# First phase of a two-layer gated cross-attention and mixture-of-experts kernel: the logarithms' rows turned and stored directly behind the roots, the first router next, its counts in VectorE's ring of banks

## The chip, the cores and the metric

One Trainium2 chip, one core. The metric is the device time of one launch in microseconds (us). All engines of the core run their own programs and meet at semaphores: TensorE (PE; its weight loads are listed as PEld), VectorE (DVE), ScalarE (ACT), GpSimd (POOL), and SyncE (SP), which here only issues DMAs.

## What is computed

64 sequences of 128 tokens with 128 features (x), and for each a context of 120 rows. Two layers, each an attention over the context and a feed-forward part, all in float32. The reference, cut to its structure:

```python
x = x + tanh(g_xattn[0]) * L0_xattn(layernorm(x), ctx, ctx)   # 16 heads of 64; cosine attention, no softmax:
    # attn = (q.k) / (|q| |k| + 1e-8);  out = attn @ v;  out @ W_out + b_out
x = x + tanh(g_ffn[0]) * L0_ffn(layernorm(x))                  # one shared expert + the best 2 of 8 experts:
    # probs = sigmoid(x @ Wr.T + rb); scores, idx = top_k(probs, 2)
    # out = silu(x Wg) * (x Wu) Wd, for the shared expert and, times its score, for each chosen one
x = x + tanh(g_xattn[1]) * L1_xattn(layernorm(x), ctx, ctx)   # 16 heads of 64, causal softmax
x = x + tanh(g_ffn[1]) * L1_ffn(layernorm(x))                  # shared expert + 4 of 8 experts, chosen by groups
```

## The kernel before

The 64 sequences are worked on in G = 16 groups of NB = 4. The program is a list of sections, each a loop over stages; every engine has one function for each stage and runs them in the list's order (`SECTIONS`, lines 136 to 145). The section that the change touches is the loop of the first phase. It has 15 trips, and trip g does

`N(g+2 loads), L0B(g), L0A(g+1), F0K(g with the keys of g+1), Q(g+1), F0Y(g), W(g)`.

A section in front of it does N, L0A, KT, Q for group 0, and one behind it does L0B, F0, F0Y, W for group 15, then builds the table for the routed experts. Later sections run the experts (X) and the second layer. They are not touched.

- **N** (SP): loads x and the context of the next group (`x_in`, `c_in`) once `x_in` is free (`xb_ready`).
- **L0B**: the attention of one group, 16 blocks n of 4 heads in pairs k = n // 2. PE forms a pair's scores (lines 1776, 1777). SP loads `er` (line 546), which holds rows of logarithms of the query norms, read back from the DRAM tensor `scratch` and spread over 120 partitions, 240 KB a block; ACT applies Tanh to it with the keys' logarithms as bias (line 1009, four instructions a block). DVE multiplies it with the scores into `pT` (line 1263). PE multiplies by the values (`attention_out`, line 1757), DVE scales by `ab`, also rows of `scratch` spread over partitions (line 597), into `oT` (line 1272), and PE projects out (line 1766). `er` has a ring of 8 blocks, `ab` of 2, so the loads of block 8 and later, and of `ab` for k = 2 and later, wait for DVE.
- **L0A**: layer norm's result is turned and projected; `qT`, `v_sb` and the sums of squares are made.
- **F0K**: PE turns the tokens for the feed-forward part, turns the values into keys (8 jobs, KT_EARLY = 5 of them early), sums the squares of the heads, computes the router's logits (line 1978) and the shared expert's gate and up products (lines 1999, 2000). ACT takes a logarithm and an exponential of the norms (`log_norms`, lines 998, 1000), Silu of the gate (line 1096), Tanh of the router's logits into `gth` (line 1098). DVE: `query_norms`, the logits `lgt`, `norm_roots` (lines 1231 to 1238; its last results are `qrow`, `rkh`, `zk`), then the two products `hid` (line 1546; the trace calls the tile pT_hid). POOL scales the values `v_sb` by `rkh`, four instructions (line 796).
- **Q**: PE transposes `qrow` into a bank of DVE's ring (line 1738), DVE copies it to `qrowT` (line 1549), SP stores it to `scratch` (line 566), waits for that store, and issues the first 8 loads of `er` and 4 of `ab`. POOL adds the bias into x1 (line 808) once DVE has read the old x1.
- **F0Y**: DVE runs `router0`: `prob` (line 1491), the comparisons `cmp_a` and `cmp_b` (lines 1469, 1470), `rank`, `sel` (line 1494, which raises `route` to 7). PE does the shared expert's down product (line 2010), waits for `route` 7, and counts the tokens of each expert in bank PM (lines 2017 to 2022). DVE adds the down product to x1 into x2 (line 1554), then makes from the counts `spot`, `start_row`, four `pick`s, `picked`, `pos`, `sc` and `held` (lines 1557 to 1573, which raise `place` to 9).
- **W**: SP stores x2 when all DVE jobs are done (line 613), then, at `place`, the scores and positions; POOL scatters the rows of `xn_F0` to their experts' rows in DRAM at `place` (8 indirect DMAs, line 821) and, when they have arrived, raises `moved` (line 824). Behind that POOL has the input norms of the next group (`input_norms`, lines 758 to 777).

PSUM has three banks for ACT's jobs (PA), four for DVE's (PD, a ring: job k waits until job k - 4 is done), and one more, PM. The tables `A_JOBS`, `D_JOBS`, `M_JOBS` and `RAISED` count for each stage how often a semaphore is raised.

## Time and profile before

| | us |
|---|---|
| median of 3 runs (2663.48 to 2681.51) | 2678.9 |
| the profiled execution | 2684.04 |
| its span, first to last instruction | 2682.4 |

| engine | busy us | share of the span |
|---|---|---|
| PE | 2256.9 | 84% |
| PEld | 1851.9 | 69% |
| DVE | 1764.1 | 66% |
| ACT | 1538.7 | 57% |
| POOL | 1176.4 | 44% |

Times in rows are us from the start of the span. In a timeline row stand: start, length (of a merged run of alike instructions), engine, line, operation, output<-inputs, shapes, count, and in brackets how long the engine had been idle before it and what ended that. PEclk is the granted clock of TensorE: 1.00 is 2.4 GHz, 0.50 is 1.2 GHz. The loop of the first phase lies between about 72 and 1127 us.

### The profile page before, as it was taken

What the parts mean: (1) busy time and instruction counts of PE and PEld (TensorE: products, weight loads), DVE (VectorE), ACT (ScalarE), POOL (GpSimd) and SP (SyncE); (2) the same over time, 40 slices, a digit from 0 to 9 for tenths busy, and PEclk for the clock granted to TensorE, in tenths of its full rate; (3) what the DMA queues carried; (4) which work ended last, traced back from release to release, by engine and by line L of the source; (5) the groups of instructions that cost most, each with busy time, mean ns of one, the idle gap of its engine ahead of it and who ended that gap; (6) DMA issues with size and microseconds to landing.
All of it is one profiled execution on the core that took longest, in us unless ns stands there. A gap on an engine that the chain in (4) does not pass through costs nothing.

```text
span 2682.4 us, 59039 instructions
## 1 busy us (share of the span) xinstructions
PE 2256.9 (84%) x17770; PEld 1851.9 (69%) x17770; DVE 1764.1 (66%) x4077; ACT 1538.7 (57%) x4488; POOL 1176.4 (44%) x1375
## 2 busy tenths in 40 slices
PE   3688888888888888849995899999999999999995
PEld 2566666666666666638994777777777777777774
DVE  4577677767767777743333677777777777777773
ACT  4455556656665655613333766667666666766660
POOL 4244444444444444422224455544555544545542
PEclk9898999989989988979997899999999999999997
DMA  2643443443434333327872011101111111110121
GB/s 85 170 110 110 111 110 110 110 110 106 108 106 109 107 100 102 102 84 213 230 230 71 21 40 28 39 27 29 38 39 39 35 39 31 36 36 22 35 29 40
DMA packets 326350, 221.13 MB, mean 82 GB/s; under 512 B 31328, under 2 KB 303776, under 8 KB 326304
## 3 DMA queue, kind: packets, MB, share of 16 engines
q1 hardware_dynamic: 311936, 174.14, 24.0%
q0 software_dynamic: 14368, 46.42, 6.4%
q8 instruction: 23, 0.38, 0.1%
q14 instruction: 23, 0.19, 0.0%
HBM read 189.80 MB, written 34.22 MB: 84 GB/s over the span
## 4 chain that ended last, share of the span: by engine, by line
issue 33%; PE 31%; POOL 15%; DVE 11%; ACT 4%; DMA 3%; SPq 1%; POOLq 1%; DVEq 0%; ACTq 0%
POOL xs L821 4%; PE PD L1757 4%; PE PM L1766 4%; PE PA L1913 3%; PE PD L2038 2%; PE PA L2052 2%; POOL rst L760 2%; PE PD L2052 2%; DMA ws<-cw_rows 2%; PE PD L1787 2%; POOL er L909 2%; DVE v_sb L1206 2%; PE PD L1684 2%; DVE xn_F L1164 1%; DVE cmp_b L1470 1%
## 5 line engine op out<-in xcount | busy, mean ns | idle before, releaser
L909 POOL TENSOR_TENSOR er<-er,rrc 128x480 f32<-128x480 f32 x256 | 259.9, 1015 | 451.1 <-DVE rrc L1366 451.1
L1055 ACT ACTIVATE er<-er,nmx 128x120 f32<-128x120 f32 x1024 | 389.2, 385 | 108.6 <-DVE nmx L1314 107.9
L1009 ACT ACTIVATE er<-er,zk 120x128 f32<-120x128 f32 x1024 | 308.6, 387 | 178.1 <-DMA er<-scratch 177.7
L1757 PE MATMUL PD<-pT_hid,v_sb 120*64 120x128 f32 x3840 | 268.9, 285 | 22.5 <-ACT pT_hid L1062 16.3
L1757 PEld LDWEIGHTS PD<-pT_hid,v_sb 120*64 120x64 f32 x3840 | 213.7, 141 | 53.2 <-ACT pT_hid L1062 14.5
L1310 DVE TENSOR_TENSOR er<-PD,mask_sum 128x480 f32<-128x480 f32 x256 | 163.8, 640 | 72.8 <-PE PD L1788 71.3
L1766 PE MATMUL PM<-wout_sb,oT 128*128 128x128 f32 x1024 | 147.2, 291 | 62.6 <-DVE oT L1272 62.0
L1055 ACT ACTIVATION_READ_ACCUMULATOR er<-er,nmx 128x1 f32 x1024 | 195.9, 191 | 0.0
L1263 DVE SCALAR_TENSOR_TENSOR pT_hid<-er,PD 120x512 f32<-120x512 f32 x256 | 164.4, 683 | 39.8 <-PE PD L1777 30.5
L796 POOL TENSOR_TENSOR v_sb<-v_sb,rkh 120x1024 f32<-120x1024 f32 x64 | 122.4, 1944 | 153.7 <-DVE zk L1238 153.7
L1766 PEld LDWEIGHTS PM<-wout_sb,oT 128*128 128x128 f32 x1024 | 126.6, 196 | 78.1 <-DVE oT L1272 70.8
L1062 ACT ACTIVATE pT_hid<-PA 120x512 f32<-120x512 f32 x256 | 149.9, 587 | 47.7 <-PE PA L1913 46.2
L1787 PE MATMUL PD<-kT,qT 64*128 64x120 f32 x1024 | 160.0, 301 | 20.3 <-DVE oT L1352 18.6
L1314 DVE TENSOR_REDUCE nmx<-er 128x4 f32<-128x480 f32 x256 | 167.2, 653 | 8.8
L1787 PEld LDWEIGHTS PD<-kT,qT 64*128 64x128 f32 x1024 | 135.4, 203 | 54.2 <-issue 25.4
L1776 PE MATMUL PD<-qT,kT 64*120 64x128 f32 x1024 | 168.9, 318 | 0.7 <-ACT kT L987 0.7
L1777 PE MATMUL PD<-qT,kT 64*120 64x128 f32 x1024 | 168.9, 318 | 0.0
L1788 PE MATMUL PD<-kT,qT 64*128 64x120 f32 x1024 | 160.1, 301 | 0.0
L1776 PEld LDWEIGHTS PD<-qT,kT 64*120 64x120 f32 x1024 | 145.9, 215 | 18.8 <-issue 16.2
L1913 PE MATMUL PA<-ident,er 128*120 128x128 f32 x1024 | 158.1, 280 | 0.1
L1014 ACT ACTIVATE qT<-PA,bq_sb 128x512 f32<-128x512 f32 x128 | 88.0, 688 | 118.9 <-PE PA L1688 118.3
L1272 DVE TENSOR_TENSOR oT<-PD,ab 128x512 f32<-128x512 f32 x128 | 87.8, 686 | 95.0 <-DMA ab<-scratch 54.6
(316 smaller groups left out, 6324.4 us busy)
## 6 DMA issues: line engine op xcount, KB each, us to landing
er<-scratch SPq DMA_DIRECT2D x256, 240.0 KB, 5.6
ab<-scratch SPq DMA_DIRECT2D x256, 128.0 KB
ws<-w_all POOLq DMA_DIRECT2D x74, 384.0 KB, 3.6
ws<-cw_rows SPq DMA_DIRECT2D x64, 256.0 KB, 4.9
xs_in<-xs SPq DMA_DIRECT2D x75, 128.0 KB, 3.4
ys<-ys_sb SPq DMA_DIRECT2D x74, 128.0 KB, 2.4
x_in<-x_kept SPq DMA_DIRECT2D x17, 256.0 KB, 2.6
x_in<-x SPq DMA_DIRECT2D x16, 256.0 KB
```

Of the source, the lines that this page charges most:

```text
L909: pool.tensor_tensor(blk, blk, rrc[:, n % RING, :].unsqueeze(2).broadcast_to([128, HB, SC]), ALU.mult).then_inc(pnorm, 1)
L1009: last = nc.scalar.activation(row, row, ACT.Tanh, bias=zk[:, head:head + 1])
L1055: last = nc.scalar.activation(row, row, ACT.Exp, bias=nmx[:, n % RING, i:i + 1], scale=-1.0, accum_out=rsm[:, n % RING, i:i + 1])
L1263: nc.vector.scalar_tensor_tensor(pT[:, s % P_RING, :, :].rearrange("p h q -> p (h q)"), er[0:SC, s % RING, :], 1.0, bank(at, s_job(s))[0:S ...
L1310: nc.vector.tensor_tensor(blk, bank(at, job)[:, 0:HB * SC].rearrange("p (h k) -> p h k", h=HB), maskb[:, n * HB // H, :].unsqueeze(1).broa ...
L1314: nc.vector.tensor_reduce(nmx[:, n % RING, :], blk, AX_X, ALU.min).then_inc(rmax, 1)
L1757: last = pe.matmul(dst[64 * (i % 2):64 * (i % 2) + 64, (i // 2) * S:(i // 2 + 1) * S], v_sb[:, b, h * DH:(h + 1) * DH], pT[:, (2 * k + i % ...
L1766: last = pe.matmul(PM[:, b * D:(b + 1) * D], oT[:, k % 2, i, :], weights[:, 4 * half + i, :], start=(half == 0 and i == 0), stop=(half == ...
L1776: up = pe.matmul(even[0:SC, cols], kT[0:64, b, t, :], qT[0:64, t, b * S:(b + 1) * S], start=True, stop=True)
L1777: low = pe.matmul(odd[0:SC, cols], kT[64:128, b, t, :], qT[64:128, t, b * S:(b + 1) * S], start=True, stop=True)
L1787: up = pe.matmul(even[:, cols], qT[0:64, t, b * S:(b + 1) * S], kT[0:64, b, t, :], start=True, stop=True)
L1913: last = pe.transpose(dst[0:SC, i * S:(i + 1) * S], er[:, n % RING, i * SC:(i + 1) * SC], ident[:])
```

## The change

In the stage F0K the transposition of `qrow` and its copy move from the stage Q to directly behind the instructions that make `qrow`: on PE behind the gate and up products and ahead of the last three jobs of keys (`turn_logs`), on DVE behind `norm_roots` (`turned_logs`); they use bank PM. SP's store waits for that copy. The router's Tanh on ACT moves ahead of the fifth job of keys and of the Silus, `router0` on DVE ahead of the products `hid`. POOL's scaling of the values waits for the router's last result (`route` 7). The counts of F0Y go to a bank of DVE's ring and are its second job there, so SP's store of x2, which waits for all DVE jobs, now also waits for the update of `start_row`. `attention_out` waits for the scaled values of its own sequence, not for those of all four. The same order holds in the sections in front of and behind the loop. The diff, without the lines of the job tables' other entries and of the run lists:

```diff
-M_JOBS = {"KT": 2, "L0B": 1, "F0": 1, "F0K": 3, "F0Y": 1, "CF": 1, "C": 2, "CL": 2, "FX": 1}
+ROUTER_JOB = {"F0": 1, "F0K": 3}
+M_JOBS = {"KT": 3, "L0B": 1, "F0": 1, "F0K": 4, "CF": 1, "C": 2, "CL": 2, "FX": 1}
...
             def s_q(g, at):
-                sp.wait_ge(d_done, at("d_done", 1))
+                sp.wait_ge(m_done, at("m_done"))
                 sp.dma_start(scratch[g], qrowT[:]).then_inc(scr_written, 16)
...
             def p_f0(g, at):
+                pool.wait_ge(route, at("route", 7))
                 scale_values(at)
...
                     log_norms(at)
+                act.wait_ge(m_done, at("m_done", ROUTER_JOB[at.stage()]))
+                nc.scalar.activation(gth[:], lgt[:], ACT.Tanh, scale=0.5).then_inc(gate_ready, 1)
+                if with_kt:
                     keys(at, kt_job(at, KT_EARLY - 1), KT_EARLY - 1)
                 for half in range(2):
                     nc.scalar.activation(sg[:, half, :], bank(at, g0_job(at, half)), ACT.Silu).then_inc(a_done, 1)
-                act.wait_ge(m_done, at("m_done", M_JOBS[at.stage()]))
-                nc.scalar.activation(gth[:], lgt[:], ACT.Tanh, scale=0.5).then_inc(gate_ready, 1)
...
+            def turned_logs(at):
+
+                dve.wait_ge(m_full, at("m_full", M_JOBS[at.stage()]))
+                nc.vector.tensor_copy(qrowT[:], PM[:, 0:128]).then_inc(m_done, 1)
...
                 if with_kt:
                     norm_roots(at)
+                    turned_logs(at)
+                router0(at)
                 for half in range(2):
                     dve.wait_ge(a_done, at("a_done", g0_job(at, half) + 1))
                     nc.vector.tensor_tensor(hid[:, 0, half, :], bank(at, half), sg[:, half, :], ALU.mult).then_inc(d_done, 1)
 
-            def v_q(g, at):
-                nc.vector.tensor_copy(qrowT[:], bank(at, 0)[:, 0:128]).then_inc(d_done, 1)
-
             def v_f0y(g, at):
-                router0(at)
...
-                dve.wait_ge(m_full, at("m_full", 1))
-                nc.vector.tensor_tensor(spot[:], PM[:, 0:NB * E].rearrange("p (b e) -> p b e", b=NB),
+                counts = bank(at, 1)
+                nc.vector.tensor_tensor(spot[:], counts[:, 0:NB * E].rearrange("p (b e) -> p b e", b=NB),
                                         start_row[:].unsqueeze(1).broadcast_to([128, NB, E]), ALU.add).then_inc(place, 1)
                 dve.wait_ge(place, at("place", 1))
-                nc.vector.tensor_tensor(start_row[:], start_row[:], PM[:, NB * E:NB * E + E], ALU.add).then_inc(m_done, 1)
+                nc.vector.tensor_tensor(start_row[:], start_row[:], counts[:, NB * E:NB * E + E], ALU.add).then_inc(d_done, 1)
...
-            def t_q(g, at):
-                pe.wait_ge(nrm, at("nrm", -2))
-                pe.transpose(d_bank(at, 0)[:, 0:128], qrow[:].rearrange("p a b -> p (a b)"), ident[:]).then_inc(d_full, 1)
+                turn_logs(at)
+
+            def turn_logs(at):
+
+                pe.wait_ge(nrm, at("nrm", 5))
+                m_bank(at, M_JOBS[at.stage()] - 1)
+                pe.transpose(PM[:, 0:128], qrow[:].rearrange("p a b -> p (a b)"), ident[:]).then_inc(m_full, 1)
...
-                        pe.wait_ge(vs_ready, at("vs", 0))
+                        pe.wait_ge(vs_ready, at("vs", k // 2 + 1 - NB))
...
                 if with_kt:
+                    turn_logs(at)
                     for j in range(KT_EARLY, 2 * NB):
                         turn_keys(at, kt_job(at, j), j)
...
-                pe.wait_ge(route, at("route", 7))
-                m_bank(at)
+                pe.wait_ge(route, at("route"))
+                dst = d_bank(at, 1)
```

## Rows read from the trace of the kernel before

**Rows 1.** Page, part 1: busy time and instructions of the engines.
```profile
PE 2256.9 (84%) x17770; PEld 1851.9 (69%) x17770; DVE 1764.1 (66%) x4077; ACT 1538.7 (57%) x4488; POOL 1176.4 (44%) x1375
```

**Rows 2.** Waits, 100 to 1130 us: us in total, times, longest.
```profile
PE PM L2017 <- DVE sel L1494: 76.3, 15, 5.1
...
POOL passed L824 <- DMA xs<-xn_F,pos: 64.5, 14, 5.1
...
DVE oT L1272 <- DMA ab<-scratch: 51.1, 34, 3.9
...
PE PM L1766 <- DVE oT L1272: 42.3, 25, 3.8
...
DVE xn_L0A L1164 <- POOL rst L777: 9.7, 9, 1.5
```

**Rows 3.** Windows, two trips: length, busy by engine, PEclk, DMA share, GB/s.
```profile
353.70:422.20 68.50, 56.02 (x481) 45.48 (x481) 49.80 (x111) 41.72 (x99) 30.48 (x35) 0.95 0.40 108
...
561.10:633.30 72.20, 60.50 (x481) 48.65 (x481) 49.82 (x111) 41.73 (x99) 30.46 (x35) 0.86 0.39 102
```

**Rows 4.** Line 1549, 100 to 1130 us: count, ns min/median/max, first and last start.
```profile
L1549 DVE COPY qrowT<-PD x15: 282/284/288, 142.7 to 1117.8; 128x128 f32<-128x128 f32 x15
```

**Rows 5.** Timeline of DVE, one trip's boundary, 558 to 587 us.
```profile
558.54 0.19 DVE L1238 TENSOR_SCALAR zk<-lg 120x64 f32<-120x64 f32 x1
559.86 1.29 DVE L1546 TENSOR_TENSOR pT_hid<-PD,oT 128x512 f32<-128x512 f32 x2 [1.13 <-ACT oT L1096]
561.07 0.28 DVE L1549 COPY qrowT<-PD 128x128 f32<-128x128 f32 x1
561.27 1.42 DVE L1491 TENSOR_SCALAR prob<-gth 128x32 f32<-128x32 f32 x1
...
564.71 2.12 DVE L1470 TENSOR_TENSOR cmp_b<-prob 128x256 f32<-128x256 f32 x1
...
573.53 0.15 DVE L1573 COPY held<-start_row 128x1 f32<-128x1 f32 x1
574.15 1.28 DVE L1263 SCALAR_TENSOR_TENSOR pT_hid<-er,PD 120x512 f32<-120x512 f32 x2 [0.48 <-PE PD L1777]
...
586.72 0.69 DVE L1272 TENSOR_TENSOR oT<-PD,ab 128x512 f32<-128x512 f32 x1 [2.85 <-DMA ab<-scratch]
```

**Rows 6.** Timeline of POOL, the same boundary.
```profile
558.89 7.66 POOL L796 TENSOR_TENSOR v_sb<-v_sb,rkh 120x1024 f32<-120x1024 f32 x4 [10.32 <-DVE zk L1238]
569.29 1.27 POOL L808 TENSOR_TENSOR x<-x_in,bias_sb 128x512 f32<-128x512 f32 x1 [2.74 <-DVE x L1554]
```

**Rows 7.** Timeline of PE, the same boundary.
```profile
558.73 0.57 PE L1723 MATMUL PA<-ident,v_sb 120*128 120x120 f32 x4
...
561.40 2.05 PE L2010 MATMUL PD<-w0d_sb,pT_hid 128*128 128x128 f32 x16 [0.38 <-DVE qrowT L1549]
...
568.55 0.63 PE L2017 MATMUL PM<-sel,earlier 128*128 128x32 f32 x2 [5.09 <-DVE sel L1494]
...
572.05 0.57 PE L1776 MATMUL PD<-qT,kT 64*120 64x128 f32 x1
```

**Rows 8.** Timeline of SP's queue, the same boundary.
```profile
561.51 0.39 SPq L566 DMA_DIRECT2D scratch<-qrowT  x1
563.11 5.74 SPq L546 DMA_DIRECT2D er<-scratch  x8
...
575.30 0.41 SPq L541 DMA_DIRECT2D x_in<-x  x1
```

**Rows 9.** Timeline of DVE in the section behind the loop, POOL idle.
```profile
1171.78 0.17 DVE L1491 TENSOR_SCALAR prob<-gth 128x32 f32<-128x32 f32 x1
...
1174.15 0.18 DVE L1494 TENSOR_SCALAR sel<-rank 128x32 f32<-128x32 f32 x1
```

**Rows 10.** Timeline of ACT, the boundary of Rows 5.
```profile
559.14 1.09 ACT L1096 ACTIVATE oT<-PA 128x512 f32<-128x512 f32 x2
560.11 0.23 ACT L1098 ACTIVATE gth<-lgt 128x32 f32<-128x32 f32 x1
```

More of the change, by code:

```diff
@@ L105 @@
           "QB": 2 * (MT - QM)} | {stage: len(a) for stage, (a, d) in WOVEN.items()}
-D_JOBS = {"L0A": 2 * NB, "Q": 1, "L0B": BLK + 2 * NB, "F0": 2, "F0K": 2, "F0Y": 1, "X": 2 * X_TRIP, "XL": 1,
+D_JOBS = {"L0A": 2 * NB, "L0B": BLK + 2 * NB, "F0": 2, "F0K": 2, "F0Y": 2, "X": 2 * X_TRIP, "XL": 1,
           "QA": QM - 2, "QB": 2 * NB - QM + 2 + EARLY} | {stage: len(d) for stage, (a, d) in WOVEN.items()}
-M_JOBS = {"KT": 2, "L0B": 1, "F0": 1, "F0K": 3, "F0Y": 1, "CF": 1, "C": 2, "CL": 2, "FX": 1}
+ROUTER_JOB = {"F0": 1, "F0K": 3}
+M_JOBS = {"KT": 3, "L0B": 1, "F0": 1, "F0K": 4, "CF": 1, "C": 2, "CL": 2, "FX": 1}
 LN1 = {"stat": NB, "aggr": NB, "rstd": 2}
@@ L115 @@
     "L0B": LN1 | {"xn1": NB, "tanh": BLK, "zq_in": 16 * BLK // RING, "ab_in": 32 * NB},
-    "F0": {"gate": 1},
-    "F0Y": {"route": 7, "place": 9},
+    "F0": {"gate": 1, "route": 7},
+    "F0Y": {"place": 9},
     "W": {"moved": 1, "kept": 48, "sent": 16 * 2 * NB},
@@ L1487, in router0 @@
             def router0(at):
-                dve.wait_ge(gate_ready, at("gate"))
+                dve.wait_ge(gate_ready, at("gate", 1))
                 nc.vector.tensor_scalar(prob[:], gth[:], 0.5, 0.5, ALU.mult, ALU.add).then_inc(route, 1)
@@ L1538, in v_f0 @@
                     query_norms(at)
-                dve.wait_ge(m_full, at("m_full", M_JOBS[at.stage()]))
+                dve.wait_ge(m_full, at("m_full", ROUTER_JOB[at.stage()]))
                 nc.vector.tensor_tensor(lgt[:], PM[:, 0:NB * E].rearrange("p (b e) -> p b e", b=NB),
@@ L1543, in v_f0 @@
                     norm_roots(at)
+                    turned_logs(at)
+                router0(at)
                 for half in range(2):
@@ L1571, in v_f0y @@
                 nc.vector.tensor_scalar(sc[:], picked[:, 2:4, :], gates[:, 2:3], None, ALU.mult).then_inc(place, 1)
-                dve.wait_ge(m_done, at("m_done", 1))
+                dve.wait_ge(d_done, at("d_done", 2))
                 nc.vector.tensor_copy(held[:], start_row[:, 0:1]).then_inc(place, 1)
@@ L1629, in _ @@
             nc.vector.tensor_copy(start_row[:], first_row[:, 0:E])
-            run_stages(dve, {"N": v_n, "L0A": v_l0a, "KT": v_kt, "Q": v_q, "L0B": v_l0b, "F0": v_f0, "F0K": v_f0, "F0Y": v_f0y,
+            run_stages(dve, {"N": v_n, "L0A": v_l0a, "KT": v_kt, "L0B": v_l0b, "F0": v_f0, "F0K": v_f0, "F0Y": v_f0y,
                              "RT": v_rt, "X": v_x, "XL": v_xl, "H": v_h, "G": v_g, "QA": v_qa, "QB": v_qb, "CF": v_c, "C": v_c, "CL": v_c, "FX": v_fx})
@@ L1993, in t_f0 @@
                             turn_head_norms(at)
-                m_bank(at, M_JOBS[at.stage()] - 1)
+                m_bank(at, ROUTER_JOB[at.stage()] - 1)
                 pe.wait_ge(a_done, at("a_done", 1))
@@ L2012, in t_f0y @@
                 last.then_inc(d_full, 1)
-                pe.wait_ge(route, at("route", 7))
-                m_bank(at)
+                pe.wait_ge(route, at("route"))
+                dst = d_bank(at, 1)
                 flat_sel = sel[:].rearrange("p b e -> p (b e)")
-                pe.matmul(PM[:, 0:NB * E], earlier[:], flat_sel, start=True, stop=False, skip_group_check=True)
+                pe.matmul(dst[:, 0:NB * E], earlier[:], flat_sel, start=True, stop=False, skip_group_check=True)
                 for d in range(1, NB):
-                    pe.matmul(PM[:, d * E:NB * E], ones[:], flat_sel[:, 0:(NB - d) * E], start=False, stop=(d == NB - 1),
+                    pe.matmul(dst[:, d * E:NB * E], ones[:], flat_sel[:, 0:(NB - d) * E], start=False, stop=(d == NB - 1),
                               skip_group_check=True)
                 for b in range(NB):
-                    last = pe.matmul(PM[:, NB * E:NB * E + E], ones[:], flat_sel[:, b * E:(b + 1) * E], start=(b == 0),
+                    last = pe.matmul(dst[:, NB * E:NB * E + E], ones[:], flat_sel[:, b * E:(b + 1) * E], start=(b == 0),
                                      stop=(b == NB - 1), skip_group_check=True)
-                last.then_inc(m_full, 1)
+                last.then_inc(d_full, 1)
             def turn_rows(at, job, k):
@@ L2060, in t_xl @@
                 expert_out(at, 0, XN - 1)
-            run_stages(pe, {"L0A": t_l0a, "KT": t_kt, "F0K": t_f0, "Q": t_q, "L0B": t_l0b, "F0": t_f0, "F0Y": t_f0y, "RT": t_rt, "XF": t_xf,
+            run_stages(pe, {"L0A": t_l0a, "KT": t_kt, "F0K": t_f0, "L0B": t_l0b, "F0": t_f0, "F0Y": t_f0y, "RT": t_rt, "XF": t_xf,
                             "X": t_x, "XL": t_xl, "QA": t_qa, "QB": t_qb, "CF": t_c, "C": t_c, "CL": t_c, "FX": t_fx})
```

## The prediction

> **What bounds the kernel.** I read the page's engine table first: TensorE is busy for 84% of the span [rows 1], but an average over stages says little about one of them. So I listed the waits of the first phase. In each of the 15 trips TensorE stands for 5.1 us until DVE's `sel` is there. Later in the trip DVE waits for the `ab` rows from DRAM and TensorE waits for DVE's `oT`. In 9 trips DVE waits for POOL's input norms, and POOL has waited up to 5.1 us in each trip for its scatter to arrive [rows 2]. The trips are (1117.8 - 142.7) / 14 = 69.65 us long on average [rows 4], between 68.5 and 72.2 us in the two windows shown, the long one at the lower granted clock [rows 3].
>
> Then I read one boundary, engine by engine. DVE finishes the roots with `zk` at 558.73, stands until the Silus are there, makes the two `hid` products to 561.15, copies `qrowT` at 561.07, and only then starts the router. `prob` takes 1.42 us and `cmp_b` 2.12 [rows 5]. POOL's scaling runs from 558.89 to 566.55 [rows 6]. With POOL idle the same router runs from 1171.78 to 1174.33, 2.55 us in all, `prob` taking 0.17 [rows 9]. So the two engines exclude each other here: each of those DVE instructions waits for the scaling instruction that is running. TensorE gets its `sel` at 568.55, counts to 572.05, and forms scores. It does all of that at what I take for the low clock level: the counts take 3.50 us [rows 7]. `place` is complete when `held` ends, at 573.68, and DVE's first attention product starts at 574.15 [rows 5]. SP asks for `x_in` only at 575.30 [rows 8], since it waits for `place` first.
>
> The binding wait is then at 586.72: the third `oT` product stood for 2.85 us until its `ab` rows had landed [rows 5]. Those rows lie in the queues behind `x_in`, `c_in` and four `er` loads, and all of these are issued behind `place`. The other late chain, scatter, `moved`, input norms, also hangs on `place`. So the gain of a trip is how much earlier `place` comes, and not how much earlier the scores start.
>
> **The change, part by part** (times of the boundary above).
>
> *Transposition and store.* TensorE has ended the gate and up products at 558.73, where it took up keys [rows 7]; the transposition takes that slot and ends near 559.0 (I allow 0.3 us). DVE is free from 558.73 and copies at 559.05 instead of 561.07 [rows 5]. SP's store follows 0.44 us behind the copy and the loads 1.60 us behind the store [rows 8], so the first loads are asked for at 561.1 instead of 563.11: 2.0 us earlier. ACT could take them: its Silus end at 560.23 [rows 10] and three jobs of keys and a table load follow. This alone starts nothing on the path, because the first product waited for scores and `place`, not for `er`. The keys that come 0.3 us later on TensorE lie in its idle time before 563.1.
>
> *Gate Tanh.* It costs 0.23 us [rows 10] and pushes the Silus back by that. If it needs a table load of its own, the bound is the time in front of the Silus, 558.73 to 559.14, plus what DVE now spends on the router: hidden either way, as `hid` starts only at 561.8. Uncovered it would cost 0.23 us.
>
> *Router first, POOL held back.* With POOL idle the router takes 2.55 us [rows 9]: 559.3 to 561.85. The `hid` products (1.29 us, a PSUM input, and of the same length with POOL running [rows 5]) end at 563.05 instead of 561.15. Down product 2.05 us, to 565.15; counts 3.50 us, to 568.65 [rows 7]. Scores start there instead of at 572.05: 3.4 us earlier. If the clock stays high the counts end earlier; that doesn't move `place` in what follows.
>
> *POOL's scaling.* 7.66 us from 561.95 to 569.6, then `x1`, 1.27 us, to about 570.9 [rows 6]. The first product by the values needs the first quarter, at 563.9, so it costs nothing; without that slack each us late would stall TensorE. But now it lies beside the end of F0Y.
>
> *End of F0Y.* `spot` to the end of `held` takes from 572.16 to 573.68, of which I count 1.52 us. Unhindered, `place` would be complete at 568.75 + 1.5 = 570.2, 3.4 us earlier. The four `pick`s have two SBUF inputs each, as `cmp_a` and `cmp_b` had. The trace shows no such three-operand instruction beside a running POOL instruction, so its price is bounded: nothing, or each waits for the POOL instruction that runs. I take the second, as `cmp_b` is the nearest row [rows 5]. The first `pick` waits to 569.6, the next one for `x1` to 570.9, then two more `pick`s, the reduction, `pos`, `sc`, `held`, some 1.3 us: `place` at 572.2, 1.5 us earlier. The Trainium skill ("SBUF — State Buffer", Who interferes with whom) says that a VectorE instruction with two SBUF inputs contends with a GpSimd instruction that reads SBUF, and the one that comes second is blocked. By that rule `place` moves by 1.5 us, without it by 3.4; rows 5, 6 and 9 agree with it for the comparisons.
>
> *Counts in the ring.* The third and fourth scores wait for the update of `start_row` (about 569.1), TensorE reaches them at 570.7: covered. SP's store of x2 waits for it too, but SP issues `ab` until about 569.8: covered by 0.7 us.
>
> *What follows.* The first product starts at 572.3 instead of 574.15 (1.85 us earlier), `x_in`, the second batch of loads and the scatter 1.5 us earlier, and so the `ab` rows at 586.72. The stall grows by some 0.35 us. Sum: 14 trips by 1.5 us, 1.9 for the last boundary (behind it no `x_in` is loaded), 0.4 us behind the loop, where the router ended only 0.4 us behind the down product: 23.3 us. Against the profiled 2684.0 that is 2660.7; against the median, 5.1 us lower, 2655.6: **2656 us**.
>
> **Rivals.**
>
> *The picks are not blocked* (2 in 10). `place` comes 3.4 us earlier, so do the loads and the scatter. 14 by 3.4, 3.4 for the last boundary, 0.4: 51.4 us, 2627 us. For it: no row shows a `pick` beside POOL; against it: `cmp_a` and `cmp_b`.
>
> *The queues give part of it back* (1.5 in 10). The DMA queues are well loaded between the first loads and the stall, and the first batch now meets the store of x2 and less of a pause before the second. If half of each trip's 1.5 us is lost, 12.8 us remain: 2666 us.
>
> *The clock takes it back* (1 in 10). Slower than before. The trip of 72.2 us ran at a granted clock of 0.86, that of 68.5 us at 0.95 [rows 3]. The stall in the middle grows, while the idle time at the boundary shrinks from two gaps to one of about 2 us. If the clock fell behind the middle stall in every trip, each would be like the long one less 1.5: 70.7 against 69.65, 14 by 1.05 = 15 us more, 2694 us. It decides once more than half of the room is used: the mean trip may rise by 1.5 us of the 2.55 between mean and longest. For it: the spread of the trips; against: the boundary's idle time, where the clock also falls, gets shorter. The Trainium skill ("TensorE: Matmul & The Clock Gate", HAM oscillation) says that idle gaps between bursts of matmuls throttle the array again; which gap does it here the rows don't settle.
>
> *It doesn't do what it says* (under 1 in 20): POOL isn't idle while the router runs. Then the router takes its old 7.2 us ahead of `hid`, and TensorE starts scores 1.3 us later than before; 2695 us. Against it: the scaling waits for `route` 7, and POOL's squares were over 10.3 us before [rows 6].
>
> **How the numbers follow.** The forecast's own case has 5 in 10, 2640 to 2666; what is left, some 5 in 100, is cases I haven't named. The range reaches to the unblocked picks below, with about 5 us for the spread of the runs (the three shown lie 18 us apart), and over the partly lost gain above: 2620 to 2678. About 1%, 27 us, is what a measurement of this kernel can tell from no change, so the line is at 2652. The unblocked picks are below it, and of the forecast's case somewhat under half: faster 0.43. Slower over 2706: only the worst of the clock: 0.06. Same: 0.51.
>
> **What would show it.** `qrowT` copied some 0.3 us behind `zk`; `prob` 0.17 and `cmp_b` 0.42 us long; the counts directly behind the down product; `held` ending 13.5 us behind the end of `zk` (before: 14.95), with one or two `pick`s stretched to a us and more; the third `oT` 1.5 us earlier against `zk`, still behind a wait for `ab`. Short `pick`s would mean the first rival. A third `oT` that didn't move would mean that the loads aren't bound to `place`, and the sum would be wrong. Trips whose mean granted clock falls under 0.9 would mean the third.

## The result, and the profile after

| | before | after |
|---|---|---|
| median, us | 2679.72 (8 runs, 2663.48 to 2688.31) | 2656.44 (8 runs, 2646.50 to 2662.25) |
| the profiled execution | 2684.04 | 2662.25 |
| its span | 2682.4 | 2660.7 |
| last `zk` of the loop starts at | 1115.2 | 1094.3 |

The ratio of after to before is 0.9911, with an interval of 0.9884 to 0.9937: 23.3 us less. That is clear of the noise, and under the 1% at which the prediction had drawn its line for faster (2652 us). The last `zk` of the loop comes 20.9 us earlier, and the span is 21.7 us shorter. So nearly all of the gain is made in the first phase.

The page's engine table after, against [rows 1]. DVE has lost 45 us of busy time: `prob`, `cmp_a` and `cmp_b` together take 69 us less, and the `pick`s 21 us more:

```profile
PE 2274.0 (85%) x17770; PEld 1860.4 (70%) x17770; DVE 1719.2 (65%) x4077; ACT 1538.7 (58%) x4488; POOL 1174.0 (44%) x1375
```

The waits of the first phase after, 100 to 1130 us, against [rows 2]. Columns: us in total, times, longest.

```profile
POOL v_sb L797 <- DVE sel L1503: 200.5, 15, 13.5
...
POOL passed L825 <- DMA xs<-xn_F,pos: 66.3, 15, 5.0
...
DVE oT L1281 <- DMA ab<-scratch: 34.6, 33, 2.5
...
PE PD L2021 <- DVE pT_hid L1557: 33.9, 15, 2.8
...
PE PM L1776 <- DVE oT L1281: 25.9, 24, 2.3
...
DVE xn_L0A L1167 <- POOL rst L778: 15.3, 12, 1.9
```

TensorE's 76.3 us of waiting for `sel` are gone. In their place stands one wait for the `hid` products, 33.9 us. The middle of the trip is less starved too: `ab` 34.6 instead of 51.1 us, `oT` 25.9 instead of 42.3. At the third `oT` alone the wait for `ab` has fallen from 2.28 us a trip, in all 14 trips, to 0.66 us, in 9 of them. Here it is in the trip shown below, against 2.85 us in [rows 5]:

```profile
577.32 0.69 DVE L1281 TENSOR_TENSOR oT<-PD,ab 128x512 f32<-128x512 f32 x1 [0.29 <-DMA ab<-scratch]
```

The wait for POOL's input norms rose from 9.7 to 15.3 us: they are now nearer to being the last.

Length of the trips: the copy of `qrowT` by its line, against [rows 4], and the windows of two trips, against [rows 3].

```profile
L1252 DVE COPY qrowT<-PM x15: 290/292/292, 141.8 to 1094.8; 128x128 f32<-128x128 f32 x15
```
```profile
552.10:619.70 67.60, 56.46 (x482) 44.70 (x481) 48.60 (x110) 41.64 (x99) 30.32 (x34) 0.92 0.40 109
619.80:688.10 68.30, 59.96 (x483) 48.22 (x482) 45.49 (x110) 41.66 (x99) 30.33 (x34) 0.88 0.39 108
```

A trip is (1094.8 - 141.8) / 14 = 68.07 us, against 69.65: 1.58 us less.

One boundary after, on DVE, against [rows 5]:

```profile
551.89 0.19 DVE L1241 TENSOR_SCALAR zk<-lg 120x64 f32<-120x64 f32 x1
552.39 0.29 DVE L1252 COPY qrowT<-PM 128x128 f32<-128x128 f32 x1 [0.31 <-PE PM L1748]
552.60 0.17 DVE L1500 TENSOR_SCALAR prob<-gth 128x32 f32<-128x32 f32 x1
...
553.15 0.42 DVE L1479 TENSOR_TENSOR cmp_b<-prob 128x256 f32<-128x256 f32 x1
...
555.16 1.29 DVE L1557 TENSOR_TENSOR pT_hid<-PD,oT 128x512 f32<-128x512 f32 x2
...
560.65 0.41 DVE L1569 SCALAR_TENSOR_TENSOR pick<-rank,spot 128x32 f32<-128x32 f32 x1
560.99 1.94 DVE L1571 SCALAR_TENSOR_TENSOR pick<-rank,prob 128x32 f32<-128x32 f32 x1
562.85 1.30 DVE L1569 SCALAR_TENSOR_TENSOR pick<-rank,spot 128x32 f32<-128x32 f32 x1
564.08 0.18 DVE L1571 SCALAR_TENSOR_TENSOR pick<-rank,prob 128x32 f32<-128x32 f32 x1
...
564.82 0.14 DVE L1580 COPY held<-start_row 128x1 f32<-128x1 f32 x1
```

and on POOL and TensorE, against [rows 6] and [rows 7]:

```profile
555.40 7.48 POOL L797 TENSOR_TENSOR v_sb<-v_sb,rkh 120x1024 f32<-120x1024 f32 x4 [13.33 <-DVE sel L1503]
562.84 1.26 POOL L809 TENSOR_TENSOR x<-x_in,bias_sb 128x512 f32<-128x512 f32 x1
```
```profile
556.58 2.05 PE L2021 MATMUL PD<-w0d_sb,pT_hid 128*128 128x128 f32 x16 [2.19 <-DVE pT_hid L1557]
558.46 0.31 PE L2028 MATMUL PD<-sel,earlier 128*128 128x32 f32 x2
```

The router now runs unhindered: `prob` 0.17, `cmp_b` 0.42. The counts follow the down product without a gap. At the end of the boundary three of the four `pick`s are stretched, to 0.41, 1.94 and 1.30 us. The second ends 0.05 us behind the last scaling instruction, the third 0.05 us behind `x1`. So the price of the collision has moved, from `prob` and the comparisons ahead of the counts to the picks behind them, and shrunk.

The next boundary looks different. Here are its down product and its picks:

```profile
624.22 3.78 PE L2021 MATMUL PD<-w0d_sb,pT_hid 128*128 128x128 f32 x16 [2.19 <-DVE pT_hid L1557]
...
629.35 1.85 PE L2033 MATMUL PD<-sel,ones 128*128 128x8 f32 x8
```
```profile
631.55 0.24 DVE L1569 SCALAR_TENSOR_TENSOR pick<-rank,spot 128x32 f32<-128x32 f32 x1
631.71 0.18 DVE L1571 SCALAR_TENSOR_TENSOR pick<-rank,prob 128x32 f32<-128x32 f32 x1
...
632.66 0.14 DVE L1580 COPY held<-start_row 128x1 f32<-128x1 f32 x1
```

The down product took 3.78 us instead of 2.05: TensorE was at the low level. The counts came so late that the picks met a POOL that was nearly done. `held` ends 13.07 us behind the end of `zk` here, and 12.88 in the trip above. Two different limits lie at almost the same place. Of the 14 trips five are like this one (13.1 us, the counts are the limit) and seven have two or three stretched `pick`s (12.9 us, POOL is). In the last two the router and POOL behind it began 0.6 us later, and `place` came at 13.6 and 13.7.

### The profile page after: what moved, and what is told of

Same layout as the page of the kernel before. It is cut to its first block, busy times and chain, and to the rows that moved or that the text cites. A ratio compares the mean times of both kernels' runs of the same rounds, so it can differ in the third digit from the quotient of the medians.

```text
span 2660.7 us, 59099 instructions
## 1 busy us (share of the span) xinstructions
PE 2274.0 (85%) x17770; PEld 1860.4 (70%) x17770; DVE 1719.2 (65%) x4077; ACT 1538.7 (58%) x4488; POOL 1174.0 (44%) x1375
## 4 chain that ended last, share of the span: by engine, by line
PE 37%; issue 31%; POOL 17%; DVE 9%; DMA 3%; ACT 2%; SPq 1%; POOLq 1%; DVEq 0%; ACTq 0%
POOL xs L822 4%; PE PD L1767 4%; PE PM L1776 4%; PE PA L1923 3%; PE PD L2049 2%; POOL v_sb L797 2%; PE PA L2063 2%; POOL rst L761 2%; PE PD L2063 2%; PE PD L1797 2%; DMA ws<-cw_rows 2%; DVE v_sb L1209 2%; POOL er L910 2%; PE PD L1691 2%; PE PM L1677 2%
## 5 line engine op out<-in xcount | busy, mean ns | idle before, releaser
L1767 PE MATMUL PD<-pT_hid,v_sb 120*64 120x128 f32 x3840 | 277.8, 292 | 52.6 <-DVE pT_hid L1272 35.3
L1767 PEld LDWEIGHTS PD<-pT_hid,v_sb 120*64 120x64 f32 x3840 | 220.8, 144 | 84.0 <-DVE pT_hid L1272 33.5
L1786 PE MATMUL PD<-qT,kT 64*120 64x128 f32 x1024 | 165.3, 312 | 0.7 <-ACT kT L989 0.7
L1787 PE MATMUL PD<-qT,kT 64*120 64x128 f32 x1024 | 165.3, 312 | 0.0
L855 POOL DMA_INDIRECT ab<-ys,pos_y x136 | 130.5, 960 | 43.4 <-issue 43.4
```

The lines of the kernel that those rows point to most:

```text
L1767: last = pe.matmul(dst[64 * (i % 2):64 * (i % 2) + 64, (i // 2) * S:(i // 2 + 1) * S], v_sb[:, b, h * DH:(h + 1) * DH], pT[:, (2 * k + i % ...
L1786: up = pe.matmul(even[0:SC, cols], kT[0:64, b, t, :], qT[0:64, t, b * S:(b + 1) * S], start=True, stop=True)
L1787: low = pe.matmul(odd[0:SC, cols], kT[64:128, b, t, :], qT[64:128, t, b * S:(b + 1) * S], start=True, stop=True)
```

## The experiments

Five points of a trip are compared below, all in us behind the end of `zk`, as means over the 14 trips of the profiled execution: `place` complete (end of `held`), start of the first attention product, of the third `oT`, of the eighth `oT`, and the next `zk` (the period). The last column is the clock granted in 0 to 15, 15 to 27, 27 to 42 and 42 us to the end. Times of the launch are medians, with the ratio to before and its interval.

| kernel | place | product | 3rd oT | 8th oT | period | clock |
|---|---|---|---|---|---|---|
| before | 14.92 | 15.40 | 27.40 | 42.74 | 69.65 | .80 .90 .95 .97 |
| after | 13.08 | 13.42 | 25.26 | 40.62 | 68.07 | .77 .85 .98 .94 |
| a_no_hold | 18.21 | 18.57 | 30.58 | 46.11 | 73.11 | .71 .87 .92 .97 |
| b_store_only | 14.87 | 15.34 | 27.18 | 42.48 | 69.32 | .78 .91 .97 .98 |
| c_router_only | 12.29 | 12.59 | 27.86 | 43.22 | 70.24 | .94 .82 .89 .97 |
| d_rank_psum | 12.49 | 12.57 | 24.81 | 40.17 | 67.52 | .82 .91 .96 .95 |
| g1_dve_later | 14.47 | 14.38 | 26.76 | 41.73 | 68.71 | .89 .78 1.0 .97 |
| g2_pool_later | 13.34 | 13.65 | 25.65 | 43.28 | 70.44 | .84 .80 .92 .98 |
| g3_sp_later | 13.36 | 13.68 | 27.76 | 42.30 | 68.99 | .86 .80 .97 .98 |
| e_fill | 13.12 | 13.43 | 25.48 | 40.92 | 68.22 | .99 .94 .92 .95 |
| i_fill_keys | 13.00 | 13.31 | 25.26 | 40.56 | 67.94 | .82 .87 .97 1.0 |
| j_rank_psum_fill_keys | 12.43 | 12.58 | 24.96 | 40.25 | 67.66 | .79 .90 .96 1.0 |
| h_rank_psum_fill_both | 12.25 | 12.17 | 24.61 | 40.50 | 67.92 | 1.0 .96 .92 1.0 |
| k_rank_psum_fill5 | 12.89 | 12.98 | 25.40 | 40.88 | 67.29 | .84 .90 .94 1.0 |

### The parts of the change

**POOL not held back** (from after):

```diff
             def p_f0(g, at):
-                pool.wait_ge(route, at("route", 7))
                 scale_values(at)
```

> The changed kernel, but POOL's scaling of the values doesn't wait for the router (route 7). Theory: the router is short only because POOL is idle beside it. Then prob takes about 1.4 us and cmp_a and cmp_b about 2.1 each again (0.17, 0.42 and 0.42 with the wait), the hid products, the down product and the counts behind them come about 4.6 us later, place about 3 us later than in the changed kernel, and the trip is about 71 us instead of 68.07: near 2700 us, slower than the kernel before. Rival (the gain comes from the earlier store, the order of the router is worth little): 2656 to 2665 us.

Measured 2732.79 us (2722.77 to 2747.92), ratio 1.0208 [1.0140, 1.0277]. The comparisons of one boundary:

```profile
585.04 0.96 DVE L1499 TENSOR_SCALAR prob<-gth 128x32 f32<-128x32 f32 x1
586.04 2.07 DVE L1477 TENSOR_TENSOR cmp_a<-prob 128x256 f32<-128x256 f32 x1
588.03 2.12 DVE L1478 TENSOR_TENSOR cmp_b<-prob 128x256 f32<-128x256 f32 x1
590.18 2.00 DVE L1482 TENSOR_TENSOR cmp_b<-cmp_b,before 128x256 f32<-128x256 f32 x1
```

The four instructions take 7.15 us instead of about 1.4, and now they stand ahead of the `hid` products. `place` comes 5.1 us later than in after, and the period is 5.0 us longer; I had expected 3 us in each. The wait of one line is worth about 76 us: without it the new order is the worse one.

**Only the early store** (from after; the transposition, its copy and the counts' bank stay, and router, Tanh and POOL go back to where they were):

```diff
             def p_f0(g, at):
-                pool.wait_ge(route, at("route", 7))
...
                     turned_logs(at)
-                router0(at)
                 for half in range(2):
...
             def v_f0y(g, at):
+                router0(at)
```

> Of the change only the transposition, the copy and the store directly behind the roots, and the counts in VectorE's ring; router, its Tanh and POOL's scaling stand as before. Theory (the trip hangs on place): the first loads come 2.0 us earlier and place doesn't move, so the trip stays at 69.65 us and the kernel at 2679 us, within 5. Rival (the trip hangs on the logarithms' rows): 15 times 1.6 to 2.0 us less, 2650 to 2655 us.

Measured 2676.78 us (2658.47 to 2686.27), ratio 0.9991 [0.9955, 1.0027]. `place` stays, and the rows' earlier requests move the third `oT` by 0.2 us and the period by 0.33. In the whole time it can't be told from nothing; the interval leaves room for 12 us.

**Only the router first** (from before; the `qrowT` copy stays behind `hid`; the values' wait by sequence, not shown, comes with it):

```diff
+                act.wait_ge(m_done, at("m_done", M_JOBS[at.stage()]))
+                nc.scalar.activation(gth[:], lgt[:], ACT.Tanh, scale=0.5).then_inc(gate_ready, 1)
+                if with_kt:
                     keys(at, kt_job(at, KT_EARLY - 1), KT_EARLY - 1)
...
             def p_f0(g, at):
+                pool.wait_ge(route, at("route", 7))
...
+                router0(at)
                 for half in range(2):
...
             def v_f0y(g, at):
-                router0(at)
```

> The kernel before, but the router with its Tanh ahead of the Silus and of the hid products, POOL's scaling behind the router, and the values' wait by sequence; transposition, copy and store stay behind the hid products, the counts in the bank PM. Theory: place comes about 1.9 us earlier as in the changed kernel, but the rows' copy now stands behind the router too and comes some 2 us later than before, so the first batch of loads reaches into the second and the third oT gains less than 2.1 us: the trip 68.3 to 69.3 us, 2660 to 2675 us. If the store's place were of no weight at all: 68.07 us and 2656 us. If the rows' lateness were on the path in full: 2690 us.

Measured 2674.58 us (2660.02 to 2693.93), ratio 0.9996 [0.9959, 1.0033]. It shows what the prediction had missed. `place` comes 2.6 us earlier than before, more than in after, and yet the third `oT` starts 0.46 us later and the period is 0.6 us longer, where I had expected it shorter (68.3 to 69.3 us). The copy of one boundary, and the first `oT` behind it:

```profile
560.78 0.28 DVE L1552 COPY qrowT<-PD 128x128 f32<-128x128 f32 x1
...
574.00 0.69 DVE L1274 TENSOR_TENSOR oT<-PD,ab 128x512 f32<-128x512 f32 x1 [1.83 <-DMA ab<-scratch]
```

`zk` had ended at 557.10. This first `oT` waits for its rows; in after it waits for TensorE. The router stands ahead of `hid`, so the copy of the rows is 3.7 us behind it instead of 2.3 as before [rows 5], and the whole first batch of loads with it. SP's queue in the same trip shows what that does to the second batch:

```profile
568.17 3.08 SPq L597 DMA_DIRECT2D ab<-scratch  x4
571.49 0.41 SPq L613 DMA_DIRECT2D x_kept<-x  x1
573.67 0.41 SPq L541 DMA_DIRECT2D x_in<-x  x1
```

`place` was complete at 569.39, but SP was still issuing the first batch. It asks for `x_in` 16.57 us behind the end of `zk`, as before (575.30 and 558.73), and the loads that feed the third `oT` stand behind that. Over the phase DVE waits 77.2 us for `ab` instead of 51.1, 3.0 us a trip at the third `oT` instead of 2.3. So there are two chains from `zk` to the third `oT`, and both pass through SP, which issues in order: rows, store, first loads; and `place`, scores, second loads. Each part of the change shortens one, and the router's part lengthens the other. Neither alone gains anything that can be measured; together they give 1.6 us a trip.

### The blocked picks

The first router's rank is reduced into PSUM (bank PM, free columns), so that each `pick` has one SBUF input instead of two:

```diff
-                    nc.vector.tensor_reduce(rank[:, :, 0:n], beats, AX_X, ALU.add).then_inc(done, 1)
+                    nc.vector.tensor_reduce(rank[:, :, 0:n] if to is None else to, beats, AX_X, ALU.add).then_inc(done, 1)
...
+            rank0 = PM[:, 128:128 + NB * E]
...
-                    nc.vector.scalar_tensor_tensor(pick[:, k, :, :].rearrange("p b e -> p (b e)"), flat(rank), float(k), flat(spot),
+                    nc.vector.scalar_tensor_tensor(pick[:, k, :, :].rearrange("p b e -> p (b e)"), rank0, float(k), flat(spot),
```

> The changed kernel, but the first router's rank is written to PSUM (bank PM), so that the four picks have one SBUF input each. Theory: the picks no longer wait for POOL. In the trips in which the counts run at the high clock (about half of them) place comes about 3 us earlier, in the others about 0.1 us. If the trip hangs on place, half of the trips get 1.5 to 3 us shorter: the mean trip 66.7 to 67.5 us, 2636 to 2648 us. If the trip hangs on something else by now: 2656 us. If a PSUM input doesn't free the picks: the picks stay at up to 1.9 us and nothing moves.

Measured 2633.80 us (2630.75 to 2643.50), ratio 0.9847 [0.9792, 0.9901], the lowest median of the study.

```profile
559.61 0.18 DVE L1571 SCALAR_TENSOR_TENSOR pick<-PM,spot 128x32 f32<-128x32 f32 x1
...
559.91 0.18 DVE L1573 SCALAR_TENSOR_TENSOR pick<-PM,prob 128x32 f32<-128x32 f32 x1
...
560.44 1.43 DVE L1579 CAST pos<-picked 128x8 int32<-128x8 f32 x1
561.79 1.31 DVE L1580 TENSOR_SCALAR sc<-picked,gates 128x8 f32<-128x8 f32 x1
563.01 0.14 DVE L1582 COPY held<-start_row 128x1 f32<-128x1 f32 x1
```

All four picks are 0.18 us long beside a running POOL. That shows what had blocked them. But the wait went to the next two instructions that read SBUF alone, `pos` and `sc`, which sat between 0.17 and 0.22 us before. In eight of the 14 trips `place` comes 12.1 to 12.2 us behind `zk`, right behind the end of `x1`. In three it comes at 13.0, because the counts end only 11.5 us behind `zk`, and in the last three at 12.7 to 12.9, because the router and POOL's scaling began 0.6 us later. I had expected 3 us in half of the trips; the wait that went on to `pos` and `sc` kept most of that. The mean gain in `place` is 0.59 us, in the third `oT` 0.45, in the period 0.55. That makes some 8 us over the first phase. The rest of the distance to after in the whole time isn't explained by the edit; it is taken up again below.

### Which chain binds behind `place`

Three delays, each behind or in front of `place` on one engine. Each was run once, so the readings go by the 14 trips of its profile, and the whole time only stands beside them (before on the same chip: 2682.89 us).

```diff
                 dve.wait_ge(d_done, at("d_done", 2))
+                for dst in (wsum, wrec):
+                    nc.vector.tensor_reduce(dst[:], x2[:], AX_X, ALU.add)
                 nc.vector.tensor_copy(held
```

> The changed kernel with two more instructions on DVE (two reductions of x2, about 0.6 us each, results unused) in front of the copy into held, so that place and the first product both come about 1.2 us later. If the trip hangs on place: 15 times 1.2 = 18 us more, trip 69.3 us, 2674 us. If a DVE delay there is absorbed: trip 68.07 us, 2656 us.

2674.57 us, the period 0.64 us longer. `place` came 1.39 us later, the first product 0.96, the third `oT` 1.50, the eighth 1.11. So most of the delay reaches the eighth `oT`, and half of it the end of the trip. What is lost on the way is in part the clock's: the last stretch was at the low level for a while in 7 of the 14 trips, against 12 in after.

```diff
                 pool.wait_ge(place, at("place"))
+                still = zeros[:].unsqueeze(1).broadcast_to([128, 2 * X_RING, D])
+                pool.tensor_tensor(ys_sb[:].rearrange("p k r d -> p (k r) d"), still, still, ALU.add)
```

> The changed kernel with one more instruction on POOL (a sum of zeros into ys_sb, about 2.5 us) between place and the scatter; DVE and SP go on at place as before. If the scatter, moved and input norms chain binds the trip: up to 2.5 us a trip, trip 70.5 us, near 2690 us. If the loads behind place bind and not the scatter: the scatter only moves out of their way, trip 68.1 us or less, 2650 to 2660 us. I hold the loads to be the tighter one, with the scatter close behind, since DVE waits for the input norms in 12 trips already: about 1 us a trip, 2670 us.

2697.62 us, the period 2.37 us longer. The extra instruction takes 1.89 us, and `place` itself comes 0.26 us later. The third `oT` moved by only 0.39 us, the eighth by 2.66: the delay comes in between them, where DVE needs POOL's input norms. Their wait rose from 15.3 to 39.8 us:

```profile
DVE xn_L0A L1169 <- POOL rst L778: 39.8, 14, 4.0
```

The clock has a share in this too. In eight of the 14 trips TensorE fell to the low level some 37 us behind `zk`, in after in one, at 35 us. Those eight are 71.5 us long on average, the other six 69.0.

```diff
+                sp.dma_start(junk[:], picked[:, 0:2, :].rearrange("p k b -> p (k b)")).then_inc(junk_written, 16)
+                sp.wait_ge(junk_written, at("junk", 16))
```

> The changed kernel with one more small store on SP's queue behind place, waited for before the stores of the scores and all later loads: SP comes some 1.8 to 2 us later there, DVE and POOL do not. If the loads behind place bind the trip: 14 times 1.8, trip 69.9 us, about 2681 us. If only the scatter's chain or the scores bind: trip 68.1 us, 2656 us.

2675.62 us, the period 0.92 us longer. In the trip at 558 us the store of the scores is asked for 2.2 us behind the extra one (573.05 and 570.84). The third `oT` came 2.5 us later, the eighth 1.68, and the input norms were hardly waited for (0.3 us in all). So the requests behind `place` set the third `oT` one to one, but over half of such a delay is gone before the trip ends: 0.8 us up to the eighth `oT`, and 0.76 in the last stretch, where the clock fell in only 4 trips. The delay of the scatter's chain, 1.89 us and 0.26 of `place`, came out as 2.37 us, the clock included. Both chains hang on `place`, as the prediction had it; which of them binds last, it hadn't said. That the scatter's is the tighter one at the end of a trip is what the two periods suggest; the clock, different in each of these runs, keeps it from being shown. I had guessed 2670 for the POOL delay, and that was wrong.

### The clock

Between the eighth `oT` and the next `zk` after needs 68.07 - 40.62 = 27.45 us, before 26.91. The granted clock there had fallen in 12 of 14 trips after and in 6 before. TensorE stands idle for 2.2 us between turning the tokens and the keys, in every trip of both kernels, so the gap alone doesn't say in which trips the clock falls. What makes it fall twice as often in after stays open. Five kernels put matmuls whose result nobody reads into the gaps.

**Nine ahead of the down product:**

```diff
+                    spare = a_bank(at, A_JOBS[at.stage()])
+                    for _ in range(9):
+                        pe.matmul(spare[:, 0:256], w0g_sb[:, 0:128], xTf[:, 0:256], start=True, stop=True)
```

> The changed kernel with nine matmuls of no use (256 columns each, about 0.21 us at the high clock, 1.9 us in all, into a free bank) on TensorE between the last keys and the down product, where it stands for 2.2 us. Theory: the down product and the counts run at the high clock in nearly all trips, so scores start 7.8 us behind the copy instead of up to 11.1; but the picks then meet POOL's scaling in all trips, and place stays where it is (12.9 instead of 13.07 us behind zk): trip 67.8 to 68.1 us, 2652 to 2657 us. Rival (the low clock at the boundary costs the trips their time): trip 66.5 us, 2632 us.

2660.42 us (2649.07 to 2663.51), ratio 0.9928 [0.9905, 0.9952]. The clock of the first 15 us went from 0.77 to 0.99, and the period from 68.07 to 68.22. Nine of them took 4.15 us, twice what I had expected; the down product began 5.51 us behind the start of the transposition instead of 4.50. And the picks still wait for POOL:

```profile
559.57 1.35 DVE L1569 SCALAR_TENSOR_TENSOR pick<-rank,spot 128x32 f32<-128x32 f32 x1
560.85 1.30 DVE L1571 SCALAR_TENSOR_TENSOR pick<-rank,prob 128x32 f32<-128x32 f32 x1
```

So `place` stayed at 13.1: with the one limit gone, the other one holds it. The rival, 66.5 us a trip, is out.

**Nine ahead of the keys** (from after):

```diff
                 if with_kt:
+                    m_bank(at)
+                    for _ in range(9):
+                        pe.matmul(PM[:, 0:256], w0g_sb[:, 0:128], w0u_sb[:], start=True, stop=True)
                     pe.wait_ge(d_done, at("d_done"))
```

> The changed kernel with nine matmuls of no use (256 columns each, into the bank PM, which is free there) on TensorE between the turning of the tokens and the first keys, where it stands for 2.2 us in every trip for the copies of the values. Theory (the low clock in the keys and in the sums of the heads' squares gives back part of what place gained): the clock of the last stretch of a trip rises from 0.94 to 1.00, the roots come 0.5 to 1 us earlier against the third oT, the trip falls from 68.07 to about 67.4 us, 2646 us. Rival (that stretch is bound by DVE and ACT): trip 68.07 us, 2656 us. The second layer isn't touched, but its trips are 75.0 us in some runs and 73.5 us in others, which moves the whole time by 15 to 18 us, so the reading goes by the trips of the first phase.

2660.09 us (2644.47 to 2666.03), ratio 0.9919 [0.9887, 0.9951]. One view of both kernels, the window 611 to 614 us: first after, then this one.

```profile
611.00:614.00 3.00, 3.00 (x22) 0.97 (x14) 1.84 (x3) 2.09 (x4) 0.00 (x0) 0.67 0.00 0
```
```profile
606.10 4.05 PE L1999 MATMUL PM<-w0u_sb,w0g_sb 128*128 128x256 f32 x18
...
611.00:614.00 3.00, 3.00 (x27) 1.50 (x28) 2.11 (x3) 2.14 (x6) 0.00 (x0) 1.00 0.00 0
```

The clock held, 1.00 in the last stretch of all trips, but 4.05 us of fillers started the keys some 1.5 us late, and that ate the gain: 0.13 us a trip.

**Both edits on d_rank_psum**: the nine ahead of the keys, and the nine in both places:

> The rank in PSUM (the picks free of POOL) and the nine matmuls ahead of the keys together. If both gains are independent: trip 67.5 - 0.6 = 66.9 us, first phase 9 us shorter than with the rank in PSUM alone, whole time 2622 to 2640 us by the second layer's trips. If the filler gives nothing: 67.5 us as with the rank alone.

> As the one with the rank in PSUM and the filler ahead of the keys, and nine more matmuls of no use ahead of the down product. The boundary then runs at the high clock in nearly all trips, so the counts end early everywhere and place comes at 12.2 us behind zk in all trips instead of 12.2 in half and 13.0 in the rest: 0.3 to 0.4 us a trip less than without the second filler, trip 66.5 us, 2615 to 2635 us. If the loads, and no longer place, bind by now: no less than with the first filler alone.

2646.61 us (2639.87 to 2656.14), ratio 0.9889 [0.9834, 0.9944], and 2649.55 us (2640.02 to 2658.23), ratio 0.9897 [0.9836, 0.9957]. Neither beats d_rank_psum, whose trip is 67.52 us: I had expected 66.9 and 66.5 us, and they are 67.66 and 67.92. The second one brings `place` to 12.25 in every trip, since no down product runs at the low level any more; that shows that both limits of `place` are what I took them for. Yet its period is the longer of the two, so here the earlier `place` didn't shorten the trip.

**Five ahead of the keys**, on d_rank_psum:

```diff
-                    for _ in range(9):
+                    for _ in range(5):
```

> The ranks in PSUM as in d_rank_psum, and ahead of the keys only 5 unused matmuls (128x256, results read by nobody) instead of 9. Nine took 4.05 us in i_fill_keys and started the keys 1.5 us late; five should take 2.25 us and fit the 2.79 us that the keys wait anyway. If the last stretch's low clock costs what the trips at full clock suggest (about 1.1 us a trip, in 13 of 14), and the fillers keep it up, the keys start on time and the period falls from 67.5 us (d_rank_psum) to about 66.5: last zk of the first phase some 13 us earlier than in d_rank_psum. Rival: the clock of the last stretch isn't what costs there, or five matmuls don't hold it: 67.5 us, as d_rank_psum. The whole time is then 2620 to 2637 us or 2634 to 2650, each by how long the second layer's trips come out.

2645.42 us (2632.76 to 2649.84), ratio 0.9889 [0.9858, 0.9920]. Five took 2.32 us and fit (`PM<-w0u_sb,w0g_sb`, 599.53 to 601.85). The last stretch fell from 27.35 to 26.41 us with the clock at 1.00 in all trips: 0.94 us, as expected. But the period fell only from 67.52 to 67.29. The copy of one trip shows where the first half of it went, and d_rank_psum's stands behind it:

```profile
612.47 0.29 DVE L1252 COPY qrowT<-PM 128x128 f32<-128x128 f32 x1 [0.92 <-PE PM L1750]
```
```profile
551.34 0.29 DVE L1252 COPY qrowT<-PM 128x128 f32<-128x128 f32 x1 [0.31 <-PE PM L1750]
```

Summed over the phase this wait is 13.8 us instead of 6.2: the roots are ready, and TensorE's gate and up products, in front of the transposition, are the last. The copy, the router and `place` (12.89 instead of 12.49) follow. The rest of it is lost in the attention, where the granted clock was 0.94 instead of 0.96 between 27 and 42 us. So what the clock costs in the last stretch is real, near 1 us a trip, but only a quarter of it comes out at the end. The median is above d_rank_psum's although the trips are shorter; the last section shows how far whole times of such kernels can be compared.

## Why the prediction was right where it was, and where not

The forecast of 2656 us against 2656.4 is closer than its steps deserve. The mechanism held: the router runs short while POOL is held back, the picks wait for POOL, `place` comes earlier, and the trip with it. But several terms were off, and their errors cancelled.

- *The sum, 23.3 us*: the medians differ by 23.3, the spans by 21.7. The 14 trips gave 22.1 us instead of 21.0. The first `zk` in front of them came 1.2 us later (141.3 against 140.1), which the sum had at nothing. Behind the last `zk` 0.8 us were gained instead of 2.3.
- *The store alone is worth nothing*: b_store_only bears it out as far as it can be measured (0.9991, the trip 0.33 us shorter). *The gain of a trip is how much earlier `place` comes*: too simple. In c_router_only `place` came 2.6 us earlier and nothing was gained, since the first loads were later. The rule holds only when the rows leave early as well. The step "This alone starts nothing on the path" was true, and yet without it the router's part gains nothing.
- *The router in 2.55 us with POOL held back*: 552.60 to 555.16, 2.56 us. *The scaling's delay costs nothing*: no row of the waits above shows the product by the values held up by it.
- *Down product 2.05 us*: too small. It is 2.05 us in only 3 of the 14 trips and 3.20 on average (3.78 in the one at 624 us). I had the low level for the counts in every trip, and high for the product. The counts take 1.85 us (558.46 to 560.31) or 3.4. The two errors cancel: scores start 10.15 us behind `zk` on average, and the forecast was 9.9.
- *The picks wait for POOL*: right, where the counts end early enough (7 of the 14 trips); a_no_hold shows the same wait on the comparisons, and d_rank_psum removes it from the picks. *`place` 1.5 us earlier*: the term that was mis-sized. It is 1.84 us. I let the first pick wait for the whole scaling, so that two more remained behind `x1`. In the first trip shown the first gets in one scaling instruction earlier, the third ends with `x1`, and only the fourth is left: `held` ends 0.86 us behind `x1`, not 1.3.
- *The counts in DVE's ring are covered*: nothing in the rows speaks against it, but no run separates it from the store.
- *Third `oT` 1.5 us earlier*: 2.14. *The stall there grows by some 0.35 us*: it shrank, from 2.28 to 0.66 us a trip, and 5 of the 14 trips no longer have it. The `ab` rows came some 2 us earlier, while DVE reached its second `oT` only 0.7 us earlier. So the loads, which the forecast had as the wait that binds, bind in part of the trips only.
- *The trip 1.5 us shorter*: 1.58, but as 2.12 us at the eighth `oT` less 0.54 in the last stretch. That part of the clock rival was real; its size was not: it had the trip 1.05 us longer than before. Its sign did show in part: the mean granted clock of the 14 trips fell from 0.92 to 0.90, and in six of them it is 0.88 or less, in one before. But much of that lies in the first 15 us (0.80 and 0.77), where POOL or the counts set `place` at nearly the same point, so it was a poor sign. The rule that I had cited from the Trainium skill ("TensorE: Matmul & The Clock Gate", HAM oscillation) is that idle gaps between bursts throttle the array. It agrees with the windows of after and i_fill_keys: with the gap ahead of the keys 0.67, with the gap filled 1.00; but the gap is as long in before, where the clock fell in 6 of 14 trips. The rule on shared ports ("SBUF — State Buffer", Who interferes with whom, in the Trainium skill) agrees with `pick`, 1.94 us with two SBUF inputs and 0.18 with one; `pos` and `sc`, like `prob` before them, are stretched with a single one, which goes beyond what I had taken from it.
- *POOL isn't idle*: this rival was not what happened, but a_no_hold made it happen, and its price was 2733 us, not 2695. I had the scores 1.3 us later than before; `place` is 3.3 us later.

## What to carry to other kernels

When a trip's end depends on a meeting of two chains, time both from the same instant: a change that helps one can lengthen the other, and each half alone can measure as zero. Before moving work, look at what POOL runs beside it and which instructions have SBUF operands only; putting one operand in PSUM frees the instruction but passes the wait to the next one without it. And a filler for TensorE's clock must be shorter than the gap that it fills, timed on the chip, and even then the gain is kept only as far as nothing else is nearly as late. When two versions are compared, compare the part that was changed, trip by trip, as well as the whole time.

## What the hardware showed that I hadn't expected

**One VectorE instruction for each of POOL's.** `pick`, `pos` and `sc` take turns with POOL. Each stretched one whose POOL instruction can be told apart in the rows ends within 0.1 us of that one's end, whether it has 32 or 8 columns. The comparisons with their 256 columns end somewhat later, `cmp_b` at 566.83 against POOL's 566.55 in rows 5 and 6. In d_rank_psum `pos` (8 columns, one input) took 1.43 us. Instructions with a PSUM input, `hid`, `spot` and the picks of d_rank_psum, kept their length beside POOL.

**The untouched second layer has more than one length.** The small copies of `qrowT` there, first and last of 16, in after and in d_rank_psum:

```profile
L1350 DVE COPY qrowT<-PD x16: 268/269/269, 1559.3 to 2632.0; 32x128 f32<-32x128 f32 x16
```
```profile
L1350 DVE COPY qrowT<-PD x16: 266/268/269, 1545.4 to 2606.0; 32x128 f32<-32x128 f32 x16
```

1072.7 us and 1060.6 us for the same instructions. Before has 1072.5, e_fill 1058.8, c_router_only 1057.1 and k_rank_psum_fill5 1058.6. The granted clock from 1650 us on is 0.95 to 0.96 in before and after and 0.97 in c_router_only and d_rank_psum. Some 12 to 15 us of the whole time lie between the two lengths. They are most of the reason why c_router_only's last `zk` of the loop is 9.1 us later than in before and its span still 8.9 us shorter (15.4 of the 18.0 us). And of the 27.1 us by which d_rank_psum's span is shorter than after's, the first phase gives 8.3 and this section 12.1; 5.6 lie between the two. It may also be behind the 25 us between before's lowest and highest run. What puts a launch into the one or the other, and whether d_rank_psum does so reliably (its four runs lie within 13 us, the lowest at 2630.75), stays open: it wasn't tried. So d_rank_psum's lowest median isn't shown to be the edit's doing beyond the 8 us of the first phase.
